# Layer-norm tiles shared between VectorE and ScalarE, a new order of stages on all engines, and the query weights loaded ahead of element 1's input

**Profile.** The page is one execution under the profiler, slowest core; times in us unless marked ns, Lnnn a source line. Parts: engine busy times, 40 slices in busy tenths (PEclk is TensorE's granted clock), DMA queues, the critical chain, the costliest instruction groups (busy, mean ns, idle before and its releaser), DMA issues.

```text
span 132.1 us, 4362 instructions; the slowest of 8 cores (127.3 to 132.1 us)
## 1 busy us (share of the span) xinstructions
PE 118.6 (90%) x1589; PEld 79.3 (60%) x1591; DVE 90.2 (68%) x203; ACT 68.7 (52%) x130; POOL 31.9 (24%) x61
## 2 busy tenths in 40 slices
PE   0694999999998999999989999999999598999990
PEld 0254677889895777474444445546677242589980
DVE  5564999368997779586526545434699999783563
ACT  4711363896559994952475357438053641346600
POOL 5655600000000092000039980000000437000160
PEclk9998569999999999995999999999999999888887
DMA  1999999977766300000064000000000000000026
GB/s 16 185 286 316 269 311 348 364 286 262 174 114 102 52 15 5 0 5 2 17 192 133 7 5 0 5 5 5 0 2 0 0 0 0 0 0 5 0 103 214
DMA packets 10900, 12.57 MB, mean 95 GB/s; under 512 B 1968, under 2 KB 7808, under 8 KB 10880
## 3 DMA queue, kind: packets, MB, share of 16 engines
q1 hardware_dynamic: 10880, 12.30, 32.4%
HBM read 5.79 MB, written 1.05 MB: 52 GB/s over the span
## 4 chain that ended last, share of the span: by engine, by line
PE 76%; POOL 6%; issue 6%; ACT 4%; DVE 4%; POOLq 1%; DVEq 1%; ACTq 0%
PE ps L844 13%; PE ps L1090 10%; PE ps L1025 8%; PE ps L1101 5%; PE ps L933 4%; PE ps L852 4%; PE ps L1060 4%; PE ps L1010 4%; PE ps L1050 4%; PE ps L1080 3%; PE ps L830 3%; ACT k_buf L786 2%; PE ps L993 2%; PE ps L896 2%; PE ps L1075 2%
## 5 line engine op out<-in xcount | busy, mean ns | idle before, releaser
L1368 DVE TENSOR_TENSOR x_buf<-ps,x_buf 128x512 f32<-128x512 f32 x16 | 11.1, 691 | 12.6 <-PE ps L1025 10.2
L756 ACT ACTIVATE x_buf<-ps,kv_scale_log 128x512 f32<-128x512 f32 x16 | 10.9, 684 | 10.8 <-PE ps L1010 10.8
L830 PE MATMUL ps<-chunk_keep 128*128 128x512 bf16 x34 | 11.6, 504 | 4.5 <-DVE chunk_keep L1169 4.5
L1025 PE MATMUL ps<-q_masked,k_buf 64*64 64x256 f32 x128 | 11.7, 417 | 0.1
L830 PEld LDWEIGHTS ps<-chunk_keep 128*128 128x128 bf16 x35 | 4.2, 122 | 10.7 <-issue 9.2
L607 POOL COPY chunk_decay<-h_buf 128x224 f32<-128x224 f32 x4 | 2.2, 589 | 29.9 <-ACT h_buf L739 29.9
L419 POOL TENSOR_TENSOR q_masked<-k_buf 128x512 f32<-128x512 f32 x2 | 2.8, 1407 | 27.2 <-ACT k_buf L786 27.2
L852 PE MATMUL ps<-ident,x_buf 128*128 128x128 f32 x32 | 6.1, 341 | 3.1 <-DVE x_buf L1207 3.1
L1129 PE MATMUL ps<-q_masked,w_fk 128*128 128x512 f32 x16 | 7.7, 629 | 0.9 <-DVE q_masked L1411 0.9
L1256 DVE TENSOR_SCALAR arg_rhs<-mask_rhs,head_bias 128x512 bf16<-128x512 bf16 x16 | 6.3, 410 | 2.1 <-POOL head_bias L553 2.1
L852 PEld LDWEIGHTS ps<-ident,x_buf 128*128 128x128 f32 x32 | 4.9, 179 | 4.6 <-issue 4.1
(11 more groups left out here) (191 smaller groups left out, 295.1 us busy)
## 6 DMA issues: line engine op xcount, KB each, us to landing
q_masked<-state SPq DMA_DIRECT2D x1, 2048.0 KB, 10.2
q_masked<-state SPq DMA_DIRECT2D x2, 1024.0 KB, 8.9
wmod_or_x<-in_L_wmod SPq DMA_DIRECT2D x4, 256.0 KB, 6.9
q_masked<-late SPq DMA_DIRECT2D x16, 64.0 KB, 2.4
wmod_or_x<-in_L_attn_x SPq DMA_DIRECT2D x8, 128.0 KB, 2.5
out<-k_buf SPq DMA_DIRECT2D x3, 256.0 KB, 2.2
x_buf<-in_L_attn_x SPq DMA_DIRECT2D x2, 256.0 KB, 4.6
x_buf<-in_L_attn_x SPq DMA_DIRECT2D x1, 512.0 KB, 8.9
```

The lines of the kernel that those rows point to most:

```text
L756: a.activation(probs[e][:, u % 2, :], bank(e, 2), ACT.Exp, scale=1.0 / GATE_NORM, bias=kv_scale_log[e][:, t:t + 1]).then_inc(decay_ready[e ...
L830: mm(dst, chunk_keep[:, 0:P], chunk_keep[:], start=True, stop=True)
L1025: last = mm(bank(e, r)[chunk_rows(c), 0:SCORE_COLS].rearrange("p (h n) -> p h n", h=GROUP), kT[e][chunk_rows(r), half, cols], q_masked[e][ ...
L1368: v.tensor_tensor(part, scores_of(e), part, ALU.mult).then_inc(probs_ready[e], 1)
```

**Timings so far.**

- time, median of 3 runs: 133.65 us (132.93 to 134.28)
- the profiled execution: its own time, its span: 133.6 us, 132.1 us (core 0)
- spans of the 8 cores: 127.3 to 132.1 us
- busy: TensorE, VectorE, ScalarE, GpSimd: 118.6, 90.2, 68.7, 31.9 us
- share of the chain that ended last: TensorE, GpSimd, issue, ScalarE, VectorE: 76%, 6%, 6%, 4%, 4%
- granted TensorE clock of core 0, whole span: 0.931
- granted clock in 14 to 20 us, 112 to 122 us, 122 us to the end: 0.59, 0.81, 0.77

**Task.**

```python
mod = (silu(c) @ wmod).reshape(16, 6, 1, 256)
sa, ca, ga, sb, cb, gb = (mod[:, i] for i in range(6))
ga, gb = (sign(g) * max(abs(g), 0.25) for g in (ga, gb))
h = layernorm(x) * (1 + ca) + sa
q, k, v = rmsnorm(h @ Wq), rmsnorm(h @ Wk), rmsnorm(h @ Wv)
gt = log_sigmoid(h @ Wgt) / 16                     # one decay per token and head
o = rmsnorm(chunked_gated_retention(q, k, v, gt))  # chunks of 64 tokens
x = x + ga * ((silu(h @ Wg) * o) @ Wo)
h = layernorm(x) * (1 + cb) + sb
xr, xk = (mu * h + (1 - mu) * previous_token(h) for mu in (mu_r, mu_k))
x = x + gb * (sigmoid(xr @ W_r) * (square(relu(xk @ W_k)) @ W_v))
```

**Change tried.** Of each layer norm's four tiles, VectorE now writes the first two and ScalarE the last two, as `z = rstd * x + norm_bias`; VectorE makes `norm_bias = -mean * rstd` first, for all four. TensorE's transposes wait for the one engine or the other. The query weights `Wq` are loaded ahead of element 1's input. The order of the stages changes on every engine, and the 5 and 10 clock-keeping matmuls around the second norm become five times 3, which first wait for the end of element 1's exponents.

```diff
@@ stage_orders(), scalar @@
-            ("norm1", 0), (("round_weights", 0), 0), ("norm1", 1), (("round_weights", 1), 0), ("modulate1", 0),
-            ("modulate1", 1), ("queries", 0), (("round_weights", 3), 0), ("decay_logits", 1), (("round_weights", 2), 0),
...
+            ("norm1", 0), ("normalize1", 0), (("round_weights", 0), 0), ("modulate1", 0), (("round_weights", 1), 0),
+            ("norm1", 1), ("normalize1", 1), (("round_weights", 3), 0), (("round_weights", 2), 0), ("modulate1", 1),
+            ("queries", 0), ("decay_logits", 1), ("queries", 1), (("value_copies", 0), 0), ("keys", 0),
...
+            4), 0), (("heads_out", 0), 0), (("exponents", 4), 1), (("heads_out", 0), 1), ("gate_copies", 1),
+            (("exponents", 5), 0), (("exponents", 5), 1), (("head_norm", 0), 0), (("exponents", 6), 0), (("exponents",
+            6), 1), (("head_norm", 0), 1), (("exponents", 7), 0), (("exponents", 7), 1), (("heads_out", 1), 0),
+            (("heads_out", 1), 1), (("head_norm", 1), 0), (("head_norm", 1), 1), ("norm2", 0), ("normalize2", 0),
+            ("modulate2", 0), ("norm2", 1), ("normalize2", 1), ("modulate2", 1), (("split_operand", 0), 1),
+            (("split_operand", 1), 1), (("relu", 0), 1), (("relu", 0), 0), (("relu", 1), 1), (("relu", 1), 0),
...
@@ stage_orders(), tensor @@
-            1), ("keys", 0), ("values", 0), ("keys", 1), ("values", 1), ("key_decays", 0), ("key_tokens", 0),
-            ("decay_products", 0), ("key_decays", 1), ("decay_products", 1), ("key_tokens", 1), ("gate_products", 0),
...
+            1), ("keys", 0), ("values", 0), ("keys", 1), ("values", 1), ("key_decays", 0), ("decay_products", 0),
+            ("decay_products", 1), ("key_tokens", 0), ("key_decays", 1), ("gate_products", 0), ("key_tokens", 1),
...
-            (("exponents", 7), 1), (("attend", 6), 1), (("scores", 7), 1), (("cross", 7), 0), (("head_eps", 1), 0),
-            (("attend", 7), 0), (("head_norm", 0), 1), (("cross", 7), 1), (("head_norm", 1), 0), (("head_eps", 1), 1),
-            (("attend", 7), 1), (("attention_out", 0), 0), (("attention_out", 1), 0), (("head_norm", 1), 1),
-            (("keep_clock", 5), 0), (("attention_out", 0), 1), (("attention_out", 1), 1), ("modulate2", 0),
-            (("keep_clock", 10), 0), ("modulate2", 1), ("ffn_keys", 0), ("ffn_keys", 1), ("receptance", 0),
...
+            (("head_eps", 1), 0), (("attend", 7), 0), (("cross", 7), 1), (("head_eps", 1), 1), (("attend", 7), 1),
+            (("head_norm", 1), 0), (("head_norm", 1), 1), (("attention_out", 0), 0), (("attention_out", 1), 0),
+            (("attention_out", 0), 1), (("attention_out", 1), 1), (("keep_clock", 3), 0), ("modulate2", 0),
+            (("keep_clock", 3), 1), (("keep_clock", 3), 2), (("keep_clock", 3), 3), (("keep_clock", 3), 4),
+            ("modulate2", 1), ("ffn_keys", 0), ("ffn_keys", 1), ("receptance", 0), ("receptance", 1), ("ffn_out", 0),
...
@@ stage_orders(), vector @@
-            (("arg_constants", 0), 0), ("norm1_stats", 0), ("logit_weights", 0), (("arg_constants", 1), 0), ("norm1",
-            0), ("first_modulation", 0), ("norm1_stats", 1), (("round_weights", 0), 0), ("norm1", 1), ("modulate1", 0),
...
+            (("arg_constants", 0), 0), ("norm1_stats", 0), ("norm1", 0), (("arg_constants", 1), 0), ("logit_weights",
             0), ("first_modulation", 0), ("norm1_stats", 1), (("round_weights", 0), 0), ("norm1", 1), ("modulate1", 0),
...
@@ loads @@
             sp.dma_start(w_gt16[:], load_rows(Wgt)).then_inc(wgt_loaded, 16)
+            sp.dma_start(w_staged[:, 0], load_rows(Wq)).then_inc(proj_loaded[0], 16)
             sp.dma_start(x_buf[1][:], x_tiles[1]).then_inc(x_loaded[1], 16)
-            for n, w in ((0, Wq), (1, Wk)):
-                sp.dma_start(w_staged[:, n], load_rows(w)).then_inc(proj_loaded[n], 16)
+            sp.dma_start(w_staged[:, 1], load_rows(Wk)).then_inc(proj_loaded[1], 16)
@@ ScalarE @@
+            def normalize(e, src, norm):
+                act.wait_ge(nbias_ready[e], norm)
+                for t in range(TILES // 2, TILES):
+                    a.activation(z[e][:, t, :], src[:, t, :], ACT.Identity, scale=rstd[e][:, t:t + 1],
+                                 bias=norm_bias[e][:, t:t + 1]).then_inc(z_ready_act[e], 1)
+
+            def normalize1(e):
+                normalize(e, x_buf[e], 1)
+
+            def normalize2(e):
+                act.wait_ge(x1_ready[e], 2)
+                normalize(e, x1[e], 2)
@@ TensorE @@
                 for t in range(TILES):
-                    pe.wait_ge(z_ready[e], before + t + 1)
+                    if t < TILES // 2:
+                        pe.wait_ge(z_ready[e], before + t + 1)
+                    else:
+                        pe.wait_ge(z_ready_act[e], before + t - TILES // 2 + 1)
...
             def keep_clock_here(_, count):
+                pe.wait_ge(decay_ready[B - 1], HALVES * TILES)
                 keep_clock(count, bank(1, 2))
@@ VectorE @@
             def normalize(e, src):
-                for t in range(TILES):
+                v.scalar_tensor_tensor(out=norm_bias[e][:], in0=ln_mv[e][:, :, 0], scalar=-1.0, in1=rstd[e][:],
+                                       op0=ALU.mult, op1=ALU.mult).then_inc(nbias_ready[e], 1)
+                for t in range(TILES // 2):
                     v.tensor_scalar(z[e][:, t, :], src[:, t, :], ln_mv[e][:, t, 0:1], rstd[e][:, t:t + 1],
                                     ALU.subtract, ALU.mult).then_inc(z_ready[e], 1)
...
             def key_tokens(e):
 
                 dve.wait_ge(*((split_placed, 16) if e else (split_step, SPLIT_DONE)))
+                dve.wait_ge(pool_const, const_count["all"])
```

More of the change, by code:

```diff
@@ L49, in stage_orders @@
         sync=[
-            ("queries", 0), (("decay_parts", 6), 1), ("queries", 1), (("query_rows", 0), 0), (("query_rows", 0), 1),
+            (("decay_parts", 6), 1), ("queries", 0), (("query_rows", 0), 0), (("query_rows", 0), 1), ("queries", 1),
             (("query_rows", 1), 0), (("query_rows", 1), 1), (("attention_out", 0), 0), (("attention_out", 0), 1),
@@ L53, in stage_orders @@
         gpsimd=[
-            ("decay_products", 1), ("decay_products", 0), ("query_decays", 0), ("gated_outputs", 0), ("gated_outputs",
-            1), ("query_decays", 1), (("split_weights", 0), 0), (("split_weights", 2), 0), ("token_shift", 0),
-            ("token_shift", 1), (("split_weights", 1), 0), ("ffn_out", 0)],
+            ("decay_products", 0), ("query_decays", 0), ("decay_products", 1), ("query_decays", 1), ("gated_outputs",
+            0), ("gated_outputs", 1), (("split_weights", 2), 0), (("split_weights", 0), 0), ("token_shift", 0),
@@ L57, in stage_orders @@
+            (("split_weights", 1), 0), ("token_shift", 1), ("ffn_out", 0)],
         scalar=[
[L58 to L61 removed]
@@ L62, in stage_orders @@
[L62 to L71, removed]
@@ new lines, in stage_orders @@
+            (("value_copies", 1), 0), ("keys", 1), (("value_copies", 0), 1), (("value_copies", 1), 1), ("key_tails", 0),
+            ("decay_products", 0), ("key_tokens", 0), ("decay_products", 1), ("scale_logs", 0), ("key_tails", 1),
+            ("key_scale", 0), ("key_tokens", 1), ("scale_logs", 1), ("key_scale", 1), ("silu_table", 0), ("gates", 0),
+            ("kv_copies", 0), ("gates", 1), ("kv_copies", 1), ("exp_table", 0), ("query_eps", 1), (("exponents", 0), 0),
+            (("exponents", 0), 1), (("exponents", 1), 0), (("exponents", 1), 1), ("raw_gates", 0), (("exponents", 2),
@@ L74, in stage_orders @@
+            ("modulate2", 0), ("norm2", 1), ("normalize2", 1), ("modulate2", 1), (("split_operand", 0), 1),
+            (("split_operand", 1), 1), (("relu", 0), 1), (("relu", 0), 0), (("relu", 1), 1), (("relu", 1), 0),
+            (("split_operand", 2), 0), (("split_operand", 3), 0), ("sigmoid", 0), (("split_operand", 2), 1),
+            (("split_operand", 3), 1), ("sigmoid", 1)],
         tensor=[
             ("modulate1", 0), ("modulate1", 1), ("decay_logits", 0), ("queries", 0), ("decay_logits", 1), ("queries",
-            1), ("keys", 0), ("values", 0), ("keys", 1), ("values", 1), ("key_decays", 0), ("key_tokens", 0),
@@ L80, in stage_orders @@
+            ("gate_products", 1), ("chunk_products", 0), ("chunk_products", 1), (("exponents", 0), 0), (("scores", 0),
+            0), (("exponents", 0), 1), ("raw_gates", 0), ("second_modulation", 0), (("scores", 0), 1), (("cross", 0),
             0), (("exponents", 1), 0), (("attend", 0), 0), (("scores", 1), 0), (("cross", 0), 1), (("exponents", 1), 1),
@@ L92, in stage_orders @@
[L92 to L96 removed]
+            (("cross", 2), 0), (("exponents", 3), 0), (("attend", 2), 0), (("scores", 3), 0), (("cross", 2), 1),
@@ new lines, in stage_orders @@
+            (("exponents", 3), 1), (("attend", 2), 1), (("scores", 3), 1), (("cross", 3), 0), (("exponents", 4), 0),
+            (("attend", 3), 0), (("scores", 4), 0), (("cross", 3), 1), (("exponents", 4), 1), (("head_eps", 0), 0),
```

(41 more changed lines are left out.)

28 lines of the change are left out of this document (2 added, 26 removed).

**Estimate beforehand.** The prediction took TensorE to bound the kernel nearly everywhere, busy 118.6 of 132.1 us. From 133.65 it took 1.0 us for the start and 0.5 for the second normalisation, reaching 132.15, say 132.2 us, between 130.1 and 134.6.

**After the run.** New time over old: 1.0314, so slower.

The change makes the kernel slower: 137.64 us, median of 4 runs (137.15 to 139.01), beside 133.97 us (132.93 to 135.01) for the kernel before on the same chip. The ratio is 1.0314, with a 95% interval of 1.0222 to 1.0406. The prediction was 132.2 us, between 130.1 and 134.6.

The account below looks back on a forecast made before the run.

Parts of the forecast that it names:

- 1.0 us in the start: Start: first logit matmul moves from 19.08 to about 18.1 us, and TensorE keeps this 1.0 us to 39 us.
- 0.5 around the second normalisation: Second normalisation: 1.03 us of clock-keeping matmuls leave the chain, about 0.5 us is given back; 0.5 us counted.
- Nothing for the rest of the reordering: All other stages: the changed order was counted as neither gain nor loss.
- a lower clock as the strongest way to a loss: TensorE waits, then a lower granted clock costs the gain and about 1.5 us more: 135.2 us; slower by over 1%, 0.20.
- Its first step: Start: VectorE takes element 0's first two tiles first, ScalarE the others, so the transposes begin about 1.5 us earlier.
- Element 1's statistics were left where they were: Start: their 13.81 us start on VectorE was kept, though their input now lands behind the query weights.
- the 0.7 us for halving VectorE's 1.38 us of normalisation: Start: half of the normalisation at 16.48 us is saved, 0.7 us of the start's gain.
- the 0.3 us: Start: about 0.3 us of gain from the new order, beside 0.7 us from the halved normalisation.
- element 1's last tile as ready near 105.6 us: Second normalisation: ScalarE's 1.28 us table load precedes its share, so element 1 gains nothing against VectorE alone at 105.46.
- The clock-keeping matmuls: Between the two attention outputs: five of them leave the stretch, 1.03 us of the chain.
- the two named dangers: TensorE waits: head-norm products right behind the last attention product; ScalarE's weight roundings waiting for loads ahead of element 1's modulation.

**Why the prediction was wrong.**

The prediction was a small gain, 133.65 to 132.2 us: 1.0 us in the start, 0.5 around the second normalisation, nothing elsewhere. The kernel became slower, 133.97 to 137.64 us in the median, with a ratio of 1.031. **Main cause:** the new order runs both elements' chunk products in one row of 256 tiny matmuls, inside which TensorE stops for 1.7 to 2.0 us on every core, and on 7 of 8 cores its granted clock falls with it, for a stage that takes 6.85 us in the mean instead of 5.59. That order alone in the kernel before costs 1.6% (1.0086 to 1.0237), and parting the row in the changed kernel takes the ratio from 1.031 to 1.011 (1.0038 to 1.0185), about two thirds of the loss. **Second:** the shared tiles put work on ScalarE ahead of what TensorE waits for, and the sharing alone in the kernel before costs 2.3% (1.0190 to 1.0267); in the changed kernel, where ScalarE has another order, the trace places only about 0.5 us of that, in the second normalisation. The two don't add up to the 3.1%, and the runs don't settle why. In the trace of the changed kernel the stages from the first cross product, early in the attention, to the end of the attention output are 2.0 us shorter than before, 1.03 of them the clock-keeping matmuls that left, and those behind the second normalisation 1.3 us; but with the chunk order alone changed the same stretches came 0.8 and 0.5 us shorter too, so not all of that is the reordering.

Point by point:

- **"Nothing for the rest of the reordering" is the step that failed most.** The prediction saw the head-norm products and the weight roundings move, and not that the chunk products lost the gate products between them. TensorE stops there for 1.69 to 2.02 us on all 8 cores, always after the 194th of 256 products, with no semaphore to wait for; the stop came at the same product when the row was put into the kernel before, with one 16 KB packet on the instruction queue as the only transfer in the 3 us around it.
- **TensorE waits there for its instructions.** The row runs faster than its instructions come: 128 products, each a matmul with its weight load, take 1.29 us where nothing holds them up, 256 instructions at 5.0 ns each, while the 195th product starts 2.2 to 2.9 us after the packet on all 32 cores of the four profiled kernels with the undivided row. In the kernel before and in the one with the sharing alone, where all of element 1's gate products stand between the two groups, 3.1 to 3.4 us pass and nothing stops. The stop belongs to a place in the program, and whether it comes depends on how soon TensorE gets there: in all eight profiled kernels the 195th product is about the 955th recorded instruction of TensorE, and with half of the gate products between the groups it still came late on 9 of 16 cores, by 0.4 to 0.9 us. The Trainium skill ("Runtime: NRT & Kernel Launch", section "Instruction fetch mechanics") says that instructions come in blocks of 16 KiB, 256 of them, fetched while the engine works on the ones before, and that the cost of crossing a boundary is "mostly hidden". The trace agrees on the block (13 packets, 0.21 MB on that queue) and shows a place where it isn't hidden, 2.0 us long.
- **A lower clock comes with the stop on most cores.** Behind the chunk products, up to the first cross product, the stage takes 6.7 to 8.0 us on 7 of 8 cores, and 5.5 on the one whose clock didn't fall; before it took 5.6. On the slowest core the granted clock is 0.51, the 1.2 GHz level, for 7 us. Of the profiled kernels, four have the undivided row; in them this stage takes over 6.6 us on 20 of 32 cores. Four have it parted; there it takes 5.61 us or less on all 32. So the clock falls often behind the long stop, not always. The prediction did name a lower clock as the strongest way to a loss, at 135.2 us, but behind other waits: those of the head-norm products and of the weight roundings.
- **The start was to gain 1.0 us and lost 0.66.** Its first step, element 0's transposes 1.5 us earlier because VectorE takes its tiles first, held on the core it was read from (12.91 to 11.34 us) but is 0.5 us in the mean of the 8 cores, and it doesn't count: TensorE takes its first logit matmul behind element 1's transposes. Two terms on that path failed. Element 1's statistics were left where they were; behind the query weights their input lands 0.7 us later (12.88 to 13.56 us). And the 0.7 us for halving VectorE's 1.38 us of normalisation weren't on the path: element 1's transposes run almost without a break as the tiles come, 1.58 us of TensorE's own time before and 1.62 after, and from their start to the first logit matmul it takes 1.39 us instead of 1.47. Nor do the 0.3 us show that were counted for the order: from element 1's statistics to its transposes it takes 3.48 us instead of 3.41. The runs bracket the loss: the first logit matmul comes at 18.4 to 18.8 us in the four kernels with the new order and the early load, at 17.8 and 18.1 in two with the old order and no sharing. With the early query weights undone it came later still, at 19.49 us, as ScalarE's rounding of them then holds up the work behind it. With the sharing alone in the old order it came 1.05 us later, for another reason: ScalarE's two new tiles, at 0.55 us each where VectorE needs 0.36, stand ahead of the modulation of element 0, on which the first product waits.
- **The second normalisation was to gain 0.5 us and lost 2.** From the end of the attention output to the end of element 1's transposes it takes 7.88 us instead of 5.81. The prediction took element 1's last tile as ready near 105.6 us, 0.75 us behind ScalarE's table load, where VectorE alone ended at 105.46. ScalarE's two tiles end 1.1 us behind the load, and VectorE's second later still (107.05 us); the term missing was GpSimd, which splits a weight matrix at that very time. VectorE's two tiles took 2.17 us beside it and 0.72 with the split moved one stage on; beside it, each tile ends 0.15 us after one of the split's two GpSimd instructions. Moving the split gave back 1.0 of the 2.07 us. About 0.5 us is the sharing, with the table load ahead of ScalarE's tiles (0.51 in the old order). The last 0.5 or so fits the order of VectorE, which now writes element 0's tiles between element 1's two residual sums, so that the second sum starts 0.73 us after the attention output instead of 0.18; this was read from the traces and not tried. The Trainium skill ("SBUF — State Buffer", section "Who interferes with whom") states that VectorE and GpSimd share a pair of ports, and that, where an instruction of VectorE uses it, whoever comes first holds it for a whole instruction while the other blocks. The 2.17 us beside 0.72 and the ends of the tiles agree with that.
- **The clock-keeping matmuls did leave the chain**, as predicted: the stage to the end of the attention output takes 9.11 us, with one more head-norm product of 1.05 in it, beside 9.18 before. Of the 0.5 us counted here, that stage shows 0.07; the head-norm product left the stage ahead of it instead.
- **Of the two named dangers, neither made TensorE wait.** ScalarE's roundings of the value and gate weights did wait for their loads, up to 1.5 us, and element 1's modulation came 1.9 us later than before (17.97 to 19.83 us in the mean); TensorE stands idle nowhere between the first logit matmul and the values on any core. The other was that the head-norm products would wait behind the last attention product. In the trace of the changed kernel (slowest core) they follow without an idle time:

```profile
93.54 0.46 PE L1081 MATMUL ps<-x_buf,v_pairs 64*32 64x64 f32 x32
93.92 2.10 PE L1101 MATMUL ps<-late,head_mean 128*128 128x512 f32 x4
95.85 3.78 PE L1122 MATMUL ps<-w_o_gated,late 128*128 128x256 f32 x16
```

What stays open: with the chunk products parted and the split moved, the changed kernel still takes 1.6% more than before (1.0119 to 1.0206). Its trace is 0.8 us longer in the start, 1.7 up to the end of the chunk products, where TensorE waits 1.6 to 2.2 us for decayed keys, since the parted products then come before their input, and stops again on most cores, and 1.1 in the second normalisation; which of these the 1.6% is, was not tried. Nor was a kernel that parts the products without that wait. Why the clock falls on some cores behind the stop and not on others, the runs don't show.

**What to carry to other kernels.**

Before an order is changed, look for long rows of tiny matmuls: a row that runs faster than its instructions come stops its engine with no wait in the program. Larger matmuls between the pieces hide the fetch if there are enough of them; here all of a gate product did, and half of it did on 7 of 16 cores. Sharing work between engines pays only if the second engine is not the one that the next stage waits for, and if the work was on the path at all; here half the tiles went from 0.36 us each to 0.55, on the engine with the modulation behind it. And when one engine's stage moves in time, look at what the engine beside it does at the new time.

**What the runs showed of the hardware that was not expected.**

- TensorE stops inside a row of 256 matmuls of 64x32 with their weight loads (512 instructions), always after the 194th, on every core of the four kernels with such a row. The stop is 1.7 to 2.3 us with the row put into the kernel before and in the changed kernel; with the weight split moved or the query weights late, where TensorE waits 1.3 us for keys after the 128th, 0.3 to 1.2 us are left of it. With half of the gate products between the 128s it is 0.4 to 0.9 us, on 9 of 16 cores. On the 41 cores that stop, TensorE goes on 2.2 to 2.9 us after a 16 KB packet starts on the instruction queue.
- VectorE's two tiles of 128x256, 0.72 us by themselves, take 2.17 beside GpSimd's cast and subtraction; a scalar_tensor_tensor on 128x4 takes 0.62 beside GpSimd's token shift and 0.16 without.
- In the profiled execution after, the granted clock reads 0.81 on all 8 cores from about 30 us on, for 6 to 15 us, with TensorE busy throughout; core 2:

```profile
30.00:34.00 4.00, 4.00 (x28) 3.86 (x27) 3.61 (x13) 1.75 (x7) 0.00 (x0) 0.81 0.78 284
```

0.81 lies between the two levels. From the first logit matmul to the end of the values this execution took 21.46 us, where the kernel before took 20.68. With the chunk products parted, the split moved, or both, which change nothing ahead of that point, it took 20.72 to 20.94 us, so the order of stages alone doesn't bring it; what does, the runs don't show.
